# Gated graph network, 32 graphs: other load order, engine assignment and first-state path in the first slot

## What was changed

The first graph's two chunks are loaded by the heads of two queues; weights are issued on one queue once they have landed. VectorE takes the statistics of chunks one by one. GpSimd computes the centred rows (`centre`) and folds w3 and w5, with one instruction each; VectorE folds w4. TensorE turns u3 after the first graph's aggregation, w4 before the second graph's last part, w3 after the state product, and does 8 and then 4 spare turns ahead of the first aggregation. Group 1's first state is turned on TensorE from `h0_rows[1]` into `r_ps` at the end of slot 0, and its hi, lo and plain forms are read from there; the way through DRAM is dropped for it (its semaphores are advanced by hand).

```diff
 # SyncE
+            sp.dma_start(x_in[0][:, 0], x_groups[0][:, 0, 0]).then_inc(first_x_loaded[0], 16)
+            sp.dma_start(x_in[0][:, NC:RC], x_groups[0][:, 1]).then_inc(first_x_loaded[1], 16)
...
+            for semaphore, turns in ((h0_blocks_done, KC), (h0_spilled, SPILL), (h0_landed, TURN)):
+                sp.sem_inc(semaphore, turns)
+            sp.wait_ge(first_x_loaded[0], 32)
+            for m in ("u3", "w4", "w3"):
+                load_mat(m)
             load_x(1, 1)
+            for m in ("w5", "u5"):
+                load_mat(m)
...
-            turn_first(1, 1)
             run_slots(slot, sp)
 # GpSimd
-                for c in range(2):
-                    for half in range(2):
...
+                nc.gpsimd.tensor_tensor(rows[m][:, :, 0:D], rows[m][:, :, 0:D], rows[m][:, :, D:2 * D],
+                                        ALU.add).then_inc(folded_sum[m], 1)
...
+            def centre(n, s, part):
+                pool.wait_ge(first_scale_done, n)
+                for rc in part:
+                    ins = nc.gpsimd.tensor_scalar(h0_rows[s][:, rc], x_in[s][:, rc], inv_std[s][:, rc:rc + 1],
+                                                  shift[s][:, rc:rc + 1], ALU.mult, ALU.add)
+                ins.then_inc(centred_done if n == 1 else h0_done, 1)
+
             for b in range(GB):
-                first_inv_std(b + 1, 0, range(NC * b, NC * (b + 1)))
-            for m in folded:
-                fold(m)
+                half = range(NC * b, NC * (b + 1))
+                first_inv_std(b + 1, 0, half)
+                centre(b + 1, 0, half)
+            pool.wait_ge(nat_lo_done, GB)
+            fold("w3")
+            fold("w5")
+            sum_biases()
             first_inv_std(GB + 1, 1, range(RC))
-            sum_biases()
+            centre(GB + 1, 1, range(RC))
 # ScalarE
+            act.dma_start(x_in[0][:, 1], x_groups[0][:, 0, 1]).then_inc(first_x_loaded[0], 16)
             act.dma_start(rows["adj"][:], adj.rearrange("(c p) k -> p c k", p=P)).then_inc(mat_loaded["adj"], 16)
-            act.dma_start(rows["u3"][:], u3_w.rearrange("(p c) k -> p c k", c=2)).then_inc(mat_loaded["u3"], 16)
...
+            reset_gate(0)
             mat_hi(5)
...
             z_sigmoids(0, 0)
-            first_rows_hi(1, 1)
+            save_rh_hi(0)
+            act.wait_ge(h0_done, 2)
+            for b in range(GB):
+                part = slice(NC * b, NC * (b + 1))
+                nc.scalar.activation(nat_hi[1][:, part], h0_rows[1][:, part], ACT.Relu).then_inc(nat_hi_done, 1)
             z_sigmoids(0, 1)
+            relu_state_hi(1, r_ps)
 # VectorE
+            dve.wait_ge(first_x_loaded[0], 32)
+            first_stats(0, halves[0])
+            first_var_eps(1, 0, halves[0])
+            dve.wait_ge(first_x_loaded[1], 16)
+            first_stats(0, halves[1][:1])
             first_shift(1, 0, halves[0])
+            first_stats(0, halves[1][1:])
+            first_var_eps(2, 0, halves[1])
             mat_lo(0)
-            dve.wait_ge(first_scale_done, 1)
-            centre(0)
+            relu_nat_lo(0, 0)
             first_shift(2, 0, halves[1])
-            first_nat_lo(0)
-            dve.wait_ge(first_scale_done, 2)
-            centre(1)
+            dve.wait_ge(mat_loaded["w4"], 16)
+            nc.vector.tensor_tensor(rows["w4"][:, :, 0:D], rows["w4"][:, :, 0:D], rows["w4"][:, :, D:2 * D],
+                                    ALU.add).then_inc(folded_sum["w4"], 1)
+            relu_nat_lo(0, 1)
             mat_lo(1)
...
 # TensorE
             turn_mat(0)
-            turn_mat(1)
-            keep_warm(WARM_TURNS)
+            keep_warm(SPARE_TURNS)
+            pe.wait_ge(first_scale_done, 1)
+            keep_warm(SPARE_TURNS // 2)
             pe.wait_ge(mat_hi_set, 1)
             first_aggregate_hi(0)
-            turn_first_rows(0)
+            pe.wait_ge(centred_done, 1)
+            turn_first_rows(0, 0, cand_ps)
             first_aggregate_lo(0)
+            turn_mat(1)
             first_aggregate_hi(1)
-            turn_first_rows(1)
+            pe.wait_ge(h0_done, 1)
+            turn_first_rows(0, 1, cand_ps)
+            turn_mat(2)
             first_aggregate_lo(1)
-            turn_mat(2)
-            turn_mat(3)
             pe.wait_ge(mat_lo_set, 2)
             state_product(0, 0)
             pe.wait_ge(agg_lo_done, 1)
+            turn_mat(3)
+            pe.wait_ge(agg_lo_done, 2)
             turn_mat(4)
...
+            pe.wait_ge(h0_done, 2)
+            for c in range(KC):
+                pe.wait_ge(r_pre_done, c + 1)
+            for b in range(GB):
+                turn_first_rows(1, b, r_ps)
             pe.wait_ge(mat_lo_set, 6)
             run_slots(slot, pe)
```

More of the change, by code:

```diff
@@ L68, in gated_graph_network @@
         WARM_TURNS = 12
+        SPARE_TURNS = 8
         rows = {m: sb(f"rows_{m}", [P, 2, sources[m].shape[1]]) for m in MATS}
@@ L78, in gated_graph_network @@
         minus_one = sb("minus_one", [P, RC])
-        centred = sb("centred", [P, RC, D])
         x_in = per_stream("x_in", [P, RC, D])
@@ L132, in gated_graph_network @@
         identity_set = sem("identity_set")
-        folded_sum = sem("folded_sum")
+        folded_sum = {m: sem(f"{m}_folded_sum") for m in folded}
         mat_turned = sem("mat_turned")
@@ L216, in prep_bank @@
         def prep_bank(n):
-            return (*z_ps, *r_ps, *agg_ps)[n]
+            return (*z_ps, r_ps[0], *agg_ps, agg_ps[0])[n]
         def by_quadrant(ap):
@@ L370, in _ @@
         def _(act):
+            act.dma_start(x_in[0][:, 1], x_groups[0][:, 0, 1]).then_inc(first_x_loaded[0], 16)
             act.dma_start(rows["adj"][:], adj.rearrange("(c p) k -> p c k", p=P)).then_inc(mat_loaded["adj"], 16)
-            act.dma_start(rows["u3"][:], u3_w.rearrange("(p c) k -> p c k", c=2)).then_inc(mat_loaded["u3"], 16)
             act.wait_ge(blank_set, 1)
             nc.scalar.activation(table_warm[:], table_warm[:], ACT.Sigmoid)
-            act.dma_start(rows["w5"][:], w5_w.rearrange("(p c) k -> p c k", c=2)).then_inc(mat_loaded["w5"], 16)
-            act.dma_start(rows["u5"][:], u5_w.rearrange("(p c) k -> p c k", c=2)).then_inc(mat_loaded["u5"], 16)
             def normalise(s):
@@ L404, in save_agg_hi, with save_shared, reset_gate @@
                     nc.scalar.activation(agg_hi[:, c], agg_ps[c][:], ACT.Copy).then_inc(agg_hi_done, 1)
[L406 to L411, removed]
+            def save_shared(q, c):
+                act.wait_ge(shared_mm, count(q, c))
+                nc.scalar.activation(shared[:, c], z_ps[c][:], ACT.Copy).then_inc(shared_saved, 1)
+            def reset_gate(q):
                 for c in range(KC):
@@ L415, in reset, with save_rh_hi @@
                                          bias=gate_bias[:, 1, c:c + 1]).then_inc(r_done, 1)
+            def save_rh_hi(q):
                 for c in range(KC):
@@ L432, in slot @@
                 if j == 1:
-                    act.wait_ge(h0_landed, TURN)
-                    first_state_hi(1)
+                    relu_first_state(1, r_ps)
                 save_agg_hi(q)
@@ L439, in slot @@
                         nc.scalar.activation(state_hi[back][:, c], h_t[back][:, c], ACT.Copy).then_inc(state_hi_done, 1)
-                save_shared(q)
-                reset(q)
+                for c in range(KC):
+                    save_shared(q, c)
+                reset_gate(q)
+                save_rh_hi(q)
                 act.wait_ge(kept_done, count(q - 1, KC - 1))
@@ L473, in first_nat_hi, with relu_state_hi, relu_first_state @@
                                          ).then_inc(nat_hi_done if c == NC - 1 else first_nat_hi_done, 1)
+            def relu_state_hi(q, banks):
+                for c in range(KC):
+                    act.wait_ge(h0_turned, count(q, c))
+                    nc.scalar.activation(state_hi[q][:, c], banks[c][:], ACT.Relu).then_inc(state_hi_done, 1)
+            def relu_first_state(q, banks):
+                for c in range(KC):
+                    act.wait_ge(state_lo_done, count(q, c))
+                    nc.scalar.activation(first_state(q, c), by_quadrant(banks[c][:]), ACT.Relu).then_inc(h0_t_saved, 1)
             mat_hi(0)
             first_nat_hi(0)
+            first_nat_hi(1)
             mat_hi(1)
[L478 to L481, removed]
+            relu_state_hi(0, cand_ps)
             save_agg_hi(0)
             mat_hi(2)
+            save_shared(0, 0)
             mat_hi(3)
-            save_shared(0)
+            save_shared(0, 1)
             mat_hi(4)
-            for c in range(KC):
-                act.wait_ge(state_lo_done, c + 1)
-                nc.scalar.activation(first_state(0, c), by_quadrant(cand_ps[c][:]), ACT.Relu).then_inc(h0_t_saved, 1)
+            relu_first_state(0, cand_ps)
+            act.wait_ge(bias_set, 4)
+            reset_gate(0)
             mat_hi(5)
[L491 to L494, removed]
             z_sigmoids(0, 0)
-            first_rows_hi(1, 1)
```

(84 more changed lines are left out.)

## The program it belongs to

```python
h = jnp.maximum(_layernorm(x, axis=-1), 0.0)
for _ in range(3):
    a = jnp.einsum('nm,bmd->bnd', adj, h)
    av = jnp.concatenate([a, a], axis=-1)
    z = jax.nn.sigmoid(_lin(av, w3_w, w3_b) + _lin(h, u3_w, u3_b))
    r = jax.nn.sigmoid(_lin(av, w4_w, w4_b) + _lin(h, u3_w, u3_b))
    hv = jnp.tanh(_lin(av, w5_w, w5_b) + _lin(r * h, u5_w, u5_b))
    h = (1.0 - z) * h + z * hv
out = x + h
```

## Baseline

| what | value |
|---|---|
| time, median of 3 runs | 828.28 us (828.19 to 828.44) |
| the profiled execution, its own time | 829.69 us |
| span of that execution in the trace | 827.9 us |
| busy: PE / DVE / ACT / POOL | 818.5 / 671.4 / 545.0 / 43.8 us |
| granted TensorE clock over the span | 0.998 of full speed |
| chain that ended last: PE / DVE / ACT / DMA | 95% / 2% / 1% / 1% |

### Its profile

How to read it: one execution, slowest core, us unless ns; L and a number is a source line. 1 busy time by engine, 2 the same in 40 slices (tenths; PEclk the granted TensorE clock), 3 DMA queues, 4 the chain that set the end, 5 groups by cost and what they waited for, 6 DMA issues and landing times.

```text
span 827.9 us, 12122 instructions
## 1 busy us (share of the span) xinstructions
PE 818.5 (99%) x4120; PEld 685.0 (83%) x4120; DVE 671.4 (81%) x1123; ACT 545.0 (66%) x938; POOL 43.8 (5%) x84
## 2 busy tenths in 40 slices
PE   8999999999999999999999999999999999999997
PEld 6788888888888888888888888888888888888886
DVE  6878888878888887888788887887888788887776
ACT  5767657666675766666776667665776667666664
POOL 4002000010001100011000110001100011000000
PEclk9999999999999999999999999999999999999999
DMA  4252353423442244423434334343343433433213
GB/s 166 75 154 77 102 149 107 125 76 111 149 135 86 77 125 152 127 76 101 136 117 127 101 95 135 115 124 109 106 127 101 129 124 102 127 87 108 86 51 102
DMA packets 71758, 92.75 MB, mean 112 GB/s; under 512 B 6592, under 2 KB 63168, under 8 KB 71744
## 3 DMA queue, kind: packets, MB, share of 16 engines
q1 hardware_dynamic: 70896, 91.12, 36.5%
q10 hardware_dynamic: 848, 1.44, 0.5%
HBM read 51.65 MB, written 40.89 MB: 112 GB/s over the span
## 4 chain that ended last, share of the span: by engine, by line
PE 95%; DVE 2%; ACT 1%; DMA 1%; issue 0%; SPq 0%; DVEq 0%
PE z_ps L743 11%; PE z_ps L737 11%; PE z_ps L739 11%; PE cand_ps L737 10%; PE cand_ps L743 10%; PE cand_ps L739 10%; PE r_ps L737 5%; PE r_ps L743 5%; PE r_ps L739 5%; PE agg_ps L764 5%; PE agg_ps L763 5%; PE agg_ps L767 5%; DMA x_in<-in_x_dram 1%; ACT h_rows L380 0%; ACT z_gate L422 0%
## 5 line engine op out<-in xcount | busy, mean ns | idle before, releaser
L414 ACT ACTIVATE r_gate<-r_gate,gate_bias 128x512 f32<-128x512 f32 x96 | 68.7, 724 | 105.3 <-DVE r_gate L568 105.3
L568 DVE TENSOR_TENSOR r_gate<-r_ps,shared 128x512 f32<-128x512 f32 x96 | 65.1, 685 | 53.8 <-PE r_ps L743 53.8
L404 ACT ACTIVATE agg_hi<-agg_ps 128x512 fp32r<-128x512 f32 x96 | 57.2, 598 | 65.7 <-PE agg_ps L767 65.7
L763 PE MATMUL agg_ps<-adj_hi,nat_hi 128*128 128x256 f32 x376 | 96.4, 280 | 0.0
L764 PE MATMUL agg_ps<-adj_lo,nat_hi 128*128 128x256 f32 x376 | 96.3, 279 | 0.0
L547 DVE TENSOR_TENSOR cand<-z_gate,cand 128x512 f32<-128x512 f32 x94 | 64.6, 688 | 30.1 <-ACT cand L398 30.1
L409 ACT ACTIVATE shared<-z_ps 128x512 f32<-128x512 f32 x96 | 57.1, 594 | 46.5 <-PE z_ps L743 46.5
L398 ACT ACTIVATE cand<-cand_ps,gate_bias 128x512 f32<-128x512 f32 x94 | 63.1, 690 | 34.8 <-PE cand_ps L743 34.8
L578 DVE TENSOR_TENSOR rh_lo<-r_gate,rh_hi 128x1024 fp32r<-128x1024 f32 x48 | 58.8, 1225 | 24.2 <-ACT rh_hi L418 23.7
L739 PE MATMUL z_ps<-state_hi,u_lo 128*128 128x512 f32 x192 | 76.1, 396 | 0.0
L739 PE MATMUL z_ps<-agg_hi,w_lo 128*128 128x512 f32 x192 | 76.0, 396 | 0.0
(11 more groups left out here) (136 smaller groups left out, 1854.5 us busy)
## 6 DMA issues: line engine op xcount, KB each, us to landing
h_scratch<-h_blocks SPq DMA_DIRECT2D x248, 128.0 KB, 2.4
h_rows<-h_scratch SPq DMA_DIRECT2D x47, 512.0 KB, 3.3
x_out<-in_x_dram SPq DMA_DIRECT2D x16, 512.0 KB, 4.5
x_in<-in_x_dram SPq DMA_DIRECT2D x15, 512.0 KB, 5.5
h_t<-h_scratch SPq DMA_DIRECT2D x15, 512.0 KB, 3.3
out_dram<-x_out SPq DMA_DIRECT2D x15, 512.0 KB, 3.0
rows_w<-in_L_gnn_w_w_dram SPq DMA_DIRECT2D x2, 512.0 KB, 8.3
x_in<-in_x_dram SPq DMA_DIRECT2D x2, 256.0 KB, 5.3
```

The costliest lines, as they stand in the source:

```text
L414: nc.scalar.activation(r_gate[:, c], r_gate[:, c], ACT.Sigmoid, bias=gate_bias[:, 1, c:c + 1]).then_inc(r_done, 1)
L568: nc.vector.tensor_tensor(r_gate[:, c], r_ps[c][:], shared[:, c], ALU.add).then_inc(r_pre_done, 1)
L763: pe.matmul(dst, nat_hi[s][:, rc, cols_d], hi["adj"][:, c], start=c == 0, stop=False)
```

## Expected

TensorE was taken to bound the kernel from slot 2 on. Gains of 1.5 and 1.7 us less 1.0 for transposes gave 2.2 us, 0.27%: 826.1 us, 8 times in 10 between 825.0 and 828.0.

## Measured

The kernel needs nearly the same time, 0.22% less.

| | before | changed |
|---|---|---|
| median | 828.28 us (828.19 to 828.44) | 826.42 us (825.9 to 827.9, 10 runs) |
| ratio, 95% interval | | 0.9978 (0.997 to 0.9986) |
| profiled execution, its span | 829.69 us, 827.9 us | 826.08 us, 824.3 us |

A forecast was written before the change was run, and what follows sets the result against it.

The forecast's parts named there:

- an earlier start of the products in slot 0: Ahead of slot 2: state and reset products begin about 1.5 us earlier, not 2.8, because GpSimd hands part back.
- stalls taken out of slot 1: Slot 1 takes 18.66 us against 17.0 on average later; 1.7 us are stalls, and nearly all go.
- eight more transposes: Turning group 1's first state on TensorE adds eight transposes, costing TensorE about 1 us.
- Only the start matters: From slot 2 on TensorE bounds the kernel, its instructions unchanged; the gain is how much earlier than 45.90 us slot 2 begins.
- The stall that the prediction named: In slot 1: the wait for the state's lo part that came through DRAM, an example within the 1.7 us of stalls.
- The first matmul moves from 10.00 to about 7.2, 2.8 us earlier: First aggregation: with rows landing sooner, its first matmul moves to about 7.2 us, 2.8 us earlier.
- Fewer bytes in front make the start early: Loads before the first aggregation: graph 0 lands some 0.8 us sooner and graph 1 some 2.5 us sooner.
- GpSimd is the new bottleneck and hands part back: Stretch before the products: four centred chunks at 1 us each, two more scale steps, and folds at 2 us each.
- a GpSimd twice as slow: Centring at twice the estimate: second graph's turn and folds 3 us later, about 828.8 us; slower overall was given 0.06.

## Review

### Why the prediction was right, and which terms were not

The prediction added up 1.5 us for an earlier start of the products in slot 0 and 1.7 us for stalls taken out of slot 1, less 1.0 us for eight more transposes: 2.2 us, 826.1 us. The changed kernel measured 826.42 us against 828.28, and 826.14 and 827.86 us in two more sets.

The main cause of the gain: slot 2 begins 2.2 us earlier (first matmul at 44.77 us in a second profile of the kernel before, at 42.53 in the first of the changed one), in two parts of like size. Done alone, turning group 1's first state on TensorE instead of sending it through DRAM took the kernel from 828.40 to 827.17 us; the loads, scale steps and folds of group 0 alone took it to 827.27. In traces the first part is 1.83 us out of slot 1 less some 0.9 us for the transposes, the second an earlier start of slot 1 by 1.38 us.

- **Only the start matters: right.** The prediction held that nothing behind the start of slot 2 changes. From slot 2's first weight load to the end both traces have 782.0 us (827.9 − 45.90 and 824.3 − 42.30).
- **Slot 1 loses 1.7 us to stalls, and eight transposes cost 1 us: right in size, only in part in the reason.** Slot 1 shrank by 1.83 us with group 0 as before and by 1.85 with it changed, and the transposes cost some 0.9. The stall that the prediction named is the wait for the lo part of the state that came through DRAM. In the second profile of before TensorE waits twice in slot 1, and each time for VectorE: 0.53 us idle for the lo part of the reset state and 0.48 us for that of group 1's state; without them the stretch around the first is 0.72 us shorter and the rest of the slot 1.11. The state had landed at 31.52 us, and VectorE reached its lo part at 33.29, behind other work. What the way through DRAM costs here is its work on ScalarE and VectorE, by these rows, and not the transfer.
- **The first matmul moves from 10.00 to about 7.2, 2.8 us earlier: the start was mis-sized.** The changed kernel did begin at 7.20. But 10.00 belongs to an execution in which the second graph's rows came late (7.92 us); with rows at 6.31 the unchanged kernel began at 8.39, so 1.2 us was to be had.
- **Fewer bytes in front make the start early: a small part of it in the short executions.** The rows did come sooner (the first graph's at 3.61 us, not 4.98), but adj, second on its queue, came later (5.01, not 4.70), and the aggregation began behind adj's turn and the spare turns. With the loads of before put back into the changed kernel, 13 of 24 executions took 826.07 to 826.76 us, at the median 0.3 us more than the short executions of the changed kernel; one of them began the aggregation at 7.48. The other 11 took 827.57 to 831.24 us. So the new loads mostly keep rows from coming late, and in the short executions the new split of the work over the engines carries the rest of group 0's part.
- **GpSimd is the new bottleneck and hands part back: wrong.** The prediction priced a centred chunk at 1 us and a fold at 2. A chunk took 0.55 to 0.74 us (pairs of 1.10 and 1.47) and a fold 1.28, and the chain from adj's turn to the start of slot 1 is TensorE's throughout. The prediction took 1.5 us for this stretch; the state product began 1.63 us earlier (12.21 against 13.84), the reset product 1.27 (15.81 against 17.08), and slot 1 1.38. That the forecast fits is luck: two errors cancelled, too late a start before and too dear a GpSimd after.
- **What set the state product before was not in the prediction.** In the second profile of the kernel before the chain runs through w4's landing and 4.31 us of GpSimd folds to the turn of w3 at 13.43 us. The changed kernel folds w4 on VectorE (0.69 us) and turns w3 behind the state product. With the folds of before, the earlier aggregation would still have waited for them until 13.39 us; with the new folds alone, TensorE had 0.39 us of idle time to win ahead of that turn. So the earlier start pays only with this move. That is read off the chain; no run did either alone.
- **What spreads the time was not in it either.** The changed kernel's executions run from 825.7 to 828.5 us. In both traces in which adj landed 0.6 to 1.0 us later, TensorE idled over 1.1 us ahead of its turn, the twelve spare turns took 2.6 to 2.8 us instead of 1.47, and slot 2 began about 2 us later. With adj ahead of the chunk of x on its queue the spread fell from 2.6 to 0.65 us, at 827.23 us; without the spare turns the kernel took 828.55. What raises TensorE's pace is open: with the old loads the turns took 2.62 us in one execution although no gap stood ahead of them. The longest executions, up to 828.46 us, lie outside the predicted range (825.0 to 828.0), which the median of each set met.

The prediction's way to a loss, a GpSimd twice as slow, did not happen. Its price of 828.8 us does not follow from the prediction's own terms: 3 us later against a gain of 2.2 us gives 829.1.

### What to carry to other kernels

A stretch that waits for loads should be judged from more than one trace: compare the profiled execution's own time with the median first, and if they differ, ask which landing was late. When work is taken off a wait, look for the second chain right behind it (here weights folded on a slow engine, 0.39 us behind TensorE's own work), since both must move. When an engine waits for data that came by a transfer, look which came last, the transfer or the engine that prepares the data. Filler work ahead of work that waits for a load can pay: without the twelve spare turns the median here was 2.4 us longer, though no trace shows why. It also lengthens when the engine's pace is low (2.77 us instead of 1.47).

### What the runs showed of the hardware

TensorE's pace nearly doubled within the first microseconds, but not always at the same place: the same twelve turns took 2.82 us at the start of the kernel, 1.47 us from 5.77 us on (a gap of 0.55 us and the turn of adj ahead of them), 2.77 us from 6.48 on (a gap of 1.12 and the turn of adj), and with the old loads 2.62 us from 5.10 on (no gap). The granted-clock column reads 1.00 over all of these, so that column alone does not show it. With the old loads it did show 0.56 and 0.58, near the lower level of 1.2 GHz, from 10 to 14 us, after a gap of 1.72 us that ended at 8.72. The Trainium skill, "TensorE: Matmul & The Clock Gate", Part 1, says that the array stands at 1.2 GHz by default and that activity releases 2.4 GHz. The factor of about two between the slow and the fast turns agrees with that; the granted-clock column over them does not.

GpSimd's add of 512 elements took 1.28 to 1.30 us in the first trace of the changed kernel. Twelve adds of 128 elements in the first trace of before took 0.45 to 0.98 us, 0.484 at the median. From the two middle values (1.288 and 0.484) an estimate is 2.1 ns an element ((1.288 − 0.484) / 384) and some 0.2 us that does not go with size. One long instruction in place of four short ones saved 0.8 us for each folded matrix (6.25 / 3 − 1.28). The Trainium skill, "GPSIMD Engine Reference", section 3.1, gives 2.6 cycles an element for a two-input add, which at 1.2 GHz is 2.2 ns, an estimate of 1.1 us for 512 elements. The slope agrees; the trace shows 1.29 us for the whole instruction.
